# Where TensorE waits for the hidden state in a recurrent turn of an LSTM stage

**Profiler page.** The page is one execution under the profiler, slowest core; times in us unless marked ns, Lnnn a source line. Parts: engine busy times, 40 slices in busy tenths (PEclk is TensorE's granted clock), DMA queues, the critical chain, the costliest instruction groups (busy, mean ns, idle before and its releaser), DMA issues.

```text
span 556.1 us, 8037 instructions
## 1 busy us (share of the span) xinstructions
PE 505.8 (91%) x2720; PEld 429.3 (77%) x2720; DVE 418.8 (75%) x952; ACT 351.6 (63%) x679; POOL 193.9 (35%) x303
## 2 busy tenths in 40 slices
PE   7998997899998999999989999998789998898894
PEld 5787775889886889899877798997567987675464
DVE  3687787888768887686588886766776888866866
ACT  2545756657676667666775675767657776356863
POOL 4503033213302644353018441510061432337940
PEclk9999999999999999999999999999989999999998
DMA  7303000000001102020210210013710000600008
GB/s 241 102 19 96 0 1 19 21 0 21 15 24 58 57 39 77 1 77 2 75 59 19 77 57 2 16 42 104 312 37 3 21 0 20 229 0 0 0 2 303
DMA packets 17453, 31.21 MB, mean 56 GB/s; under 512 B 1498, under 2 KB 6020, under 8 KB 17284
## 3 DMA queue, kind: packets, MB, share of 16 engines
q1 hardware_dynamic: 16420, 30.17, 15.7%
q10 hardware_dynamic: 992, 0.52, 0.3%
HBM read 19.16 MB, written 11.53 MB: 55 GB/s over the span
## 4 chain that ended last, share of the span: by engine, by line
PE 46%; DVE 28%; ACT 9%; issue 8%; POOL 6%; POOLq 1%; DVEq 1%; DMA 1%; ACTq 0%
PE gate_ps L1107 9%; PE gate_ps L1109 8%; PE gate_ps L1108 8%; ACT gate L669 4%; PE pre_ps L1107 3%; PE pre_ps L1109 3%; PE pre_ps L1108 3%; PE post_ps L1107 3%; POOL z_back L444 3%; PE post_ps L1109 2%; PE post_ps L1108 2%; ACT gate L659 2%; DVE cell L949 2%; DVE cell L944 2%; DVE gate L954 2%
## 5 line engine op out<-in xcount | busy, mean ns | idle before, releaser
L659 ACT ACTIVATE gate<-gate_ps,gate_bias 128x256 f32<-128x256 f32 (+2 forms) x312 | 163.0, 563 | 38.3 <-PE gate_ps L1109 36.3
L1107 PE MATMUL gate_ps<-by_class_hi,wih_hi 128*128 128x256 f32 (+2 forms) x264 | 85.8, 325 | 13.2 <-issue 10.8
L669 ACT ACTIVATE gate<-cell 128x512 f32<-128x512 f32 (+2 forms) x88 | 45.3, 515 | 71.1 <-DVE cell L944 42.9
L410 POOL TENSOR_TENSOR by_class_lo<-h,by_class_hi 128x256 fp32r<-128x256 f32 (+1 forms) x40 | 35.4, 884 | 150.4 <-ACT by_class_hi L667 150.4
L1109 PE MATMUL gate_ps<-by_class_lo,wih_hi 128*128 128x256 f32 (+2 forms) x264 | 84.0, 318 | 0.0
L1108 PE MATMUL gate_ps<-by_class_hi,wih_lo 128*128 128x256 f32 (+2 forms) x264 | 83.9, 318 | 0.0
L1107 PEld LDWEIGHTS gate_ps<-by_class_hi,wih_hi 128*128 128x128 f32 x264 | 50.2, 190 | 21.1 <-issue 13.3
L1107 PE MATMUL gate_ps<-hstep_hi,whh_hi 128*128 128x256 f32 (+2 forms) x192 | 60.3, 314 | 0.0
L1109 PE MATMUL gate_ps<-hstep_lo,whh_hi 128*128 128x256 f32 (+2 forms) x192 | 60.2, 314 | 0.0
L1108 PE MATMUL gate_ps<-hstep_hi,whh_lo 128*128 128x256 f32 (+2 forms) x192 | 60.2, 313 | 0.0
L1108 PEld LDWEIGHTS gate_ps<-by_class_hi,wih_lo 128*128 128x128 f32 x264 | 50.2, 190 | 3.6
(11 more groups left out here) (294 smaller groups left out, 1284.0 us busy)
## 6 DMA issues: line engine op xcount, KB each, us to landing
x_pre<-in_x SPq DMA_DIRECT2D x16, 256.0 KB, 2.8
x<-in_x SPq DMA_DIRECT2D x16, 256.0 KB, 2.7
z_spill<-z_ring SPq DMA_DIRECT2D x8, 512.0 KB, 2.9
z_back<-z_spill SPq DMA_DIRECT2D x8, 512.0 KB, 6.8
x_spill<-x SPq DMA_DIRECT2D x12, 256.0 KB, 2.0
x_back<-x_spill SPq DMA_DIRECT2D x1, 3072.0 KB, 11.8
out<-x_back SPq DMA_DIRECT2D x12, 256.0 KB, 2.6
x<-in_adj SPq DMA_DIRECT2D x1, 1024.0 KB, 5.4
```

Source lines behind the costliest of these rows:

```text
L410: nc.gpsimd.tensor_tensor(lo, states, f32(hi), ALU.subtract).then_inc(later_lo, 1)
L659: nc.scalar.activation(gate[:, tile_of(g), gt, 0:size], gate_ps[k % GATE_BANKS][:, 0:size], ACT.Tanh if gt == G_GATE else ACT.Sigmoid, bia ...
L669: nc.scalar.activation(gate[:, tile_of(g), G_GATE, 0:size], cell[:, tile_of(g), 0:size], ACT.Tanh)\
L1107: nc.tensor.matmul(ps, w[0], m[0], start=start, stop=False)
```

**Timings so far.**

| what | value |
|---|---|
| time, median of three runs | 559.87 us (558.25 to 560.62) |
| the profiled execution's own time | 558.27 us |
| its span | 556.1 us |
| TensorE, matmuls | 505.8 us busy (91%), 2720 |
| TensorE, weight loads | 429.3 us busy (77%) |
| VectorE | 418.8 us busy (75%) |
| ScalarE | 351.6 us busy (63%) |
| GpSimd | 193.9 us busy (35%) |
| chain that ended last | PE 46%, DVE 28%, ACT 9%, issue 8%, POOL 6% |
| mean granted TensorE clock | 0.993 of full speed |

**Reference program.**

```python
h = relu(layernorm(x))
# first stage
h = relu(adj @ (h @ Wg0 + bg0))
h = relu(adj @ (h @ Wg1 + bg1))
for p in range(1, 5):
    nw = 512 // p
    wins = h[:, :nw * p, :].reshape(B * nw, p, H)
    last = lstm_last(Wih[p-1], Whh[p-1], bih[p-1], bhh[p-1], wins)
    h = h.at[:, arange(nw) * p + (p-1), :].set(last.reshape(B, nw, H))
x = x + h
# second stage, with batch norms over all graphs
h = relu(layernorm(x))
x = x + bn(relu(bn(A_hat @ h @ W1.T + b1)) @ W2.T + b2)
# one LSTM step
g = x_t @ Wih.T + h @ Whh.T + bias
i, f, gg, o = split(g, 4)
c = sigmoid(f) * c + sigmoid(i) * tanh(gg)
h = sigmoid(o) * tanh(c)
```

**Modification.** In a turn with a step above 0, TensorE waits for `step_lo`, the state of the chain's turn before. That wait stood ahead of the turn's first gate. It now stands in the first gate only, behind its three matmuls with the inputs and ahead of its three with the state. The waits for the inputs (`later_lo`, `class_lo`) and for the PSUM bank (`gates_act`) stay where they were, and no matmul is added, removed or put in another place.

```diff
                     inputs = [part[:, chain, step * size:(step + 1) * size] for part in by_class]
-                    if step > 0:
-                        pe.wait_ge(step_lo, STEP_AT[PREV[g]])
                 for j, gt in enumerate(gates_of(step)):
...
                     ps = gate_ps[k % GATE_BANKS][:, 0:size]
                     last = product(ps, [part[:, p - 1, gt, :] for part in wih], inputs, True, step == 0)
                     if step > 0:
+                        if j == 0:
+                            pe.wait_ge(step_lo, STEP_AT[PREV[g]])
                         last = product(ps, [part[:, p - 2, gt, :] for part in whh],
                                        [part[:, chain, 0:size] for part in hstep], False, True)
```

**Outcome.** Change in run time: -0.35%.

Over 17 runs of each, the changed kernel takes 557.88 us (554.50 to 559.27) and the kernel before 559.54 us (557.51 to 561.61). The ratio is 0.9965, with a 95% interval of 0.9951 to 0.9979: the change saves 0.35%, about 2.0 us (1.2 to 2.7); the two medians differ by 1.7 us. The forecast was 3.4 us.

The account below looks back on a forecast made before the run. TensorE, busy for 91% of the span, was taken to set the pace. Gaps of 2.7, 0.45 and 1.4 us made 4.6; less half of 1.4 and 1 us, plus 0.5 us, about 3.4 us off 559.9: 556.5 us, range 553.8 to 559.6.

Parts of the forecast that it names:

- That the gaps were waits for the state, and that three input products fit in: Ahead of a recurrent turn's first input product: 13.3 us idle in nine gaps, each giving back at most about 0.7 us.
- That TensorE's order is the order of everything else where the change acts: In recurrent turns: TensorE, busy for 91% of the span, sets the pace and its order is that of everything else.
- four gaps of p = 2 give 2.7 us: Gaps early in a round, ahead of input products: three matmuls fill at most about 0.7 us each, 2.7 us in all.
- less 1 us for early gain that may come back: Early in the rounds: part of the gain may return as longer waits for ScalarE and VectorE, 1 us taken off.
- 0.45 us for the gap at p = 3: The one early gap where p is 3: estimated by columns to give back 0.45 us.
- Half of 1.4 us in the last 25 us: Four gaps late in the recurrence give 1.4 us; only half counted, as waits run through VectorE almost without a break.
- 0.5 us because a gap filled in part may spare a fall of the clock: After the longest gap a load took 0.29 us, elsewhere 0.19 us; sparing some of the clock's fall gains 0.5 us.
- The way to the other side: In each of 48 recurrent turns the wait inside an accumulation costs 0.1 us: about 562.5 us; no separate chance given.

**Why the prediction was partly right.**

The measured time, 557.9 us, lies in the predicted range of 553.8 to 559.6 us and the direction was right. That says little, as the range reached almost to the time before. The saving, 2.0 us (1.7 us between the medians), is about half of the 3.4 us forecast, and the kernel stayed within 0.5%, which had a chance of 0.43 against 0.52 for a larger gain.

The main cause of what was measured: of the nine gaps in which TensorE waited for the state, only those give time back behind which TensorE's own products are the next thing needed. To see it, subtract the start of each TensorE instruction in the kernel before from its start in the changed one; this is its position, and what stays behind the next wait is kept. By positions the kernel keeps 1.4 us. Of that, 0.9 us lies in the narrow turns (p = 3 and 4); the four wide gaps (p = 2, 512 columns), worth 2.7 us by themselves, kept 0.46 us.

- **That the gaps were waits for the state, and that three input products fit in.** Right. TensorE's weight loads ahead of input products stood idle for 8.6 us and not 21.1 us, and 8.8 us came back under the state's name. A wide gap shrank by 0.7 us, as three matmuls at 0.23 us say.
- **That TensorE's order is the order of everything else where the change acts, so that four gaps of p = 2 give 2.7 us, less 1 us for early gain that may come back.** This step failed. In the first three rounds TensorE was at least 0.7 us further ahead in the turn and 0.00 to 0.04 us ahead behind its next wait. Some 2.1 us came back as longer waits, not 1 us. In the second round the next wait grew from 0.48 to 1.11 us. It is for an operand that VectorE writes 5.87 us behind the start of the state's low part, in both kernels, after work that needs none of the products brought forward. The Trainium skill (Perfetto Trace Analysis, section Per-engine timelines) states that VectorE and ScalarE take their instructions strictly first in, first out; the traces agree, with the same order and the same 5.87 us in both. Only the fourth round kept something of its wide gap: 0.7 us, less 0.3 us because a stretch of half clock behind the gap fell on nine matmuls and not seven, 0.41 us in all.
- **How that was shown.** With the wait moved in the wide turns alone, the position behind the next wait was that of the kernel before to 0.04 us in three rounds. With the second network's aggregation product, which waits for that operand, one turn later, the 0.7 us lasted up to 200 us and then went into a wait for ScalarE that grew from 2.90 to 3.48 us. With 1.2 us of VectorE's work left out in the second and third round, the 0.7 us outlasted the next waits in both (0.69 and 0.65 us), and VectorE moved with TensorE. In the first round the next wait, for another operand of VectorE, grew from 1.29 to 1.93 us by the change. With the 1.2 us of VectorE's work left out it was 0.12 us, and 0.84 us with the waits moved as well, so the wait for VectorE took the whole gain again. The whole times of these kernels scatter too much to tell; the positions do. The wait of 0.48 us close behind the second round's turn stood in the trace before the change, and a forecast could have started from it.
- **0.45 us for the gap at p = 3.** Nearly right: 0.32 to 0.33 us were kept in three traces.
- **Half of 1.4 us in the last 25 us.** Right in size: 0.55 to 0.59 us were kept. With the wait moved in the narrow turns alone, one of the four gains went into a wait of 0.46 us for ScalarE.
- **0.5 us because a gap filled in part may spare a fall of the clock.** Not settled. Behind the longest gap the stretch of half clock was there in the first trace of the changed kernel, where it cost 1.6 us against 1.3 us before, and was missing in the second, which saved the 1.3 us. Over all nine traces it came in four of the five with that gap filled and in two of the four with it whole. The kernel before had a mean granted clock of 0.9860 and the changed one 0.9886 on the same chip, 0.8 us at 3.2 us for 0.01 (a line through the spans of 136 runs), but with an uncertainty of 0.003. In all five pairs of kernels that differ by moved waits, those with more waits moved had the higher mean clock, by 0.0004 to 0.0046. That leans towards a real gain of some tenths of a microsecond, and it could explain why 2.0 us were measured and the positions show 1.4 us; it is argued and not shown.
- **The way to the other side, a cost of 0.1 us in each turn where the wait now stands inside an accumulation.** It does not exist here: over four recurrent turns without a gap, with the wait moved, TensorE's position against the kernel before changed by less than 0.01 us. Its price was also added up wrongly: 48 turns of 0.1 us are 4.8 us, which gives 564.7 us, or 561.3 us with the forecast saving taken off, and not 562.5 us.

**What to carry to other kernels.**

A gap on a busy engine is worth filling only up to the slack of the engine that ends the next wait. Ahead of a forecast, follow that next wait back: if it ends in a chain that does not contain the work brought forward (here a chain of VectorE and ScalarE of 5.87 us), the gain does not get past that wait, however full the engine is. When times scatter by more than the effect, subtract the start times of the same instruction in two traces; a step of 0.3 us that stays is then plain to see. A second trace of each kernel is needed, as such steps also come without a cause in the change: 0.4 us between 250 and 262 us in one trace of the changed kernel and none in the other.

**What the runs showed of the hardware.**

The granted clock was not the same from run to run of one kernel: 0.974 to 0.991 over 35 runs of the kernel before on one chip. The traces show it as separate stretches at half clock, in which 512-column matmuls follow each other by 0.43 us and not 0.23 us. The Trainium skill (TensorE: Matmul & The Clock Gate, section What's actually happening) gives the clock of the array as 1.2 GHz in the throttled state and 2.4 GHz in the busy one; the granted clock of 0.5 in these stretches agrees. Stretches began near the same places in several traces (53, 96, 405 us), but at none of these places in all: the gap of 1.87 us at 51 us is in the trace before and in the one after, and only the second has half clock behind it. A line through the spans of 136 runs (one offset for each kernel and chip) gives 3.2 us for 0.01 of clock. So this scatter, some 5 us, was larger than the effect of the change.

Relieving VectorE of 1.2 us in each of three rounds, with the wait for the state where it was before the change, made the kernel 2.9 us (0.6%) faster, although TensorE is busy for 91% of the span and VectorE for 75%. The clock may have a part in that: the mean was 0.9896 against 0.9860, which is 1.1 us by the same line. The wait of about 0.5 us behind the wide turn was gone in two rounds.
